# Four conditioned layers on one core: when the later layers' weights are converted, where the base bias is added, and one wait for updates

### What is the reference?

```python
x = x + swiglu_ffn(dynamic_conv1x1(x))            # layer 0: 512 -> 1792 -> 512
x = x + lora_moe(grouped_conv9(x) + ctx + bias)   # layer 1
x = x + bias_moe(dynamic_conv1x1(x))              # layer 2: 64 experts, top 8
x = x + sign_linear(dynamic_conv1x1(x))           # layer 3: 8 experts

def lora_moe(x):                                  # 8 experts, rank 16, top 2
    probs = softmax(x @ W_router.T)
    p, i = top_k(probs, 2);  p = p / sum(p)
    combine = sum(one_hot(i) * p)
    h = einsum('nd,erd->ner', x, A_stack) * combine[..., None]
    return x @ W_base.T + b_base + einsum('ner,eor->no', h, B_stack) * 2.0

def bias_moe(x):
    w, i = top_k(softmax(x @ router_weight.T + router_bias), 8)
    return x * sum(w) + dense(w, i) @ expert_bias

def sign_linear(x):
    r = softmax(x @ gate_w.T)
    return (x * (r @ in_scale)) @ sign(weight).T * (r @ out_scale) + bias
```

### What was edited?

Five edits. ScalarE converts the later layers' weights after its part of layer 1's third group (`g == 2`) instead of ahead of the first, in an unrolled loop. GpSimd adds the base bias tile by tile: groups 0 to 2 once layer 1's weights have landed and group 2 is split, group 3 after its own split. The transfers are reordered: the last `put_back`, `regroup(2)` and `bias(1, 2)` are issued ahead of the later layers' weights. TensorE waits for all updates of `x_all` at the end of a layer 2 group only where another group follows. ScalarE copies the first output scale of layer 3's first group ahead of that group's two first high parts.

```diff
--- before.py
+++ after.py
@@ -366,14 +366,15 @@
                 sp.dma_start(dst[:], A[src]).then_inc(s_weights1, 16)
             regroup(1)
             bias(1, 1)
+            put_back(G - 1)
+            regroup(2)
+            bias(1, 2)
             sp.wait_ge(s_up, G * M)
             for dst, src in ((eb2, "eb2"), (inc3, "inc3"), (outc3, "outc3"), (wsg, "wsg"),
                              (wr2, "wr2"), (rb2, "rb2"), (wr3, "wr3"), (bias3, "bias3")):
                 sp.dma_start(dst[:], A[src]).then_inc(s_weights23, 16)
-            put_back(G - 1)
-            for g in range(2, G):
-                regroup(g)
-                bias(1, g)
+            regroup(3)
+            bias(1, 3)
             for g in range(G):
                 stage(g)
                 bias(2, g)
@@ -467,29 +468,27 @@
                 block_diagonal(0, g)
                 split_c(g)
                 part(g - 1)
+            def base_bias(g):
+                for j in range(g * GT, (g + 1) * GT):
+                    pool.tensor_tensor(x_all[:, j, :], x_all[:, j, :], bbase[:], ALU.add).then_inc(s_base_bias, 1)
+
+            pool.wait_ge(s_weights1, LOADS1)
+            pool.wait_ge(s_parted, NT - GT)
+            for g in range(G - 1):
+                base_bias(g)
             block_diagonal(2, 0)
             part(G - 1)
-
-
-            def base_bias(g):
-                pool.wait_ge(s_weights1, LOADS1)
-                xg = x_all[:, ds(g * GT, GT), :]
-                pool.tensor_tensor(xg, xg, bbase[:].unsqueeze(1).broadcast_to([P, GT, D]),
-                                   ALU.add).then_inc(s_base_bias, 1)
-
             pool.wait_ge(s_parted, NT)
-            base_bias(0)
+            base_bias(G - 1)
             pool.wait_ge(s_weights23, 16 * 8)
             pool.wait_ge(s_w_hi, 4)
             half = P // 2
-            pool.wait_ge(s_base_bias, 1)
+            pool.wait_ge(s_base_bias, NT)
             pool.tensor_tensor(eb_lo[:], eb2[:], eb_hi[:].bitcast(F32), ALU.subtract).then_inc(s_w_lo, 1)
             pool.wait_ge(s_w_lo, 1)
             for n, (w, src) in enumerate(((in_w, inc3), (out_w, outc3))):
                 pool.tensor_tensor(w[half:P], src[half:P], w[half:P].bitcast(F32), ALU.subtract).then_inc(s_w_lo, 1)
                 pool.wait_ge(s_w_lo, n + 2)
-            with pool.Fori(1, G) as g:
-                base_bias(g)
 
 
             def add_scaled(g):
@@ -747,10 +746,10 @@
                     mm(bank(j), wT[:, cols(j)], eb_lo[:], False, True).then_inc(s_product[2], 1)
                 if more:
                     router2(g + 1)
+                    pe.wait_ge(s_x_new[2], GT * (g + 1))
                 else:
                     pe.wait_ge(s_w_hi, 4)
                     router3(0)
-                pe.wait_ge(s_x_new[2], GT * (g + 1))
 
 
             def router3(g):
@@ -895,20 +894,20 @@
             layer0(G - 1, False)
 
 
-            act.wait_ge(s_weights23, 16 * 8)
-            act.wait_ge(s_product[0], G * GT)
-            for dst, src in ((eb_hi, eb2), (in_w, inc3), (out_w, outc3)):
-                copy(dst[:], src[:]).then_inc(s_w_hi, 1)
-            act.activation(sgn[:], wsg[:], ACT.Sign).then_inc(s_w_hi, 1)
-
             def exp(s_ready, s_done, g, width):
                 act.wait_ge(s_ready, g + 1)
                 act.activation(ex[:, :, 0:width], lg[:, :, 0:width], ACT.Exp).then_inc(s_done, 1)
 
-            with act.Fori(0, G) as g:
+            for g in range(G):
                 exp(s_shifted1, s_exp1, g, E1)
                 act.wait_ge(s_hm_turned, g + 1)
                 copy(hmT[:], bank(4)).then_inc(s_hmT, 1)
+                if g == 2:
+                    act.wait_ge(s_weights23, 16 * 8)
+                    act.wait_ge(s_product[0], G * GT)
+                    for dst, src in ((eb_hi, eb2), (in_w, inc3), (out_w, outc3)):
+                        copy(dst[:], src[:]).then_inc(s_w_hi, 1)
+                    act.activation(sgn[:], wsg[:], ACT.Sign).then_inc(s_w_hi, 1)
 
             def scaled(g, j):
                 act.wait_ge(s_c_back, GT * g + j + 1)
@@ -946,9 +945,12 @@
                     act.wait_ge(s_out_scale, GT * g + j + 1)
                     copy(osc[:, j], bank(j)).then_inc(s_osc, 1)
 
+                if g == 0:
+                    out_scale(0)
                 high(0)
                 high(1)
-                out_scale(0)
+                if g > 0:
+                    out_scale(0)
                 high(2)
                 high(3)
                 for j in range(1, GT):
@@ -1121,11 +1123,11 @@
             with dve.Fori(0, G - 1) as g:
                 route1(g)
                 cond1(g + 1)
-                dve.wait_ge(s_base_bias, g + 1)
+                dve.wait_ge(s_base_bias, GT * (g + 1))
                 residual(1, g)
             route1(G - 1)
             cond(2, 0, SPARING)
-            dve.wait_ge(s_base_bias, G)
+            dve.wait_ge(s_base_bias, NT)
             residual(1, G - 1)
 
 
```

### What did one profiled run look like?

One profiled execution on the slowest core, in us unless ns is written; L12 is line 12 of the kernel. 1 busy time (PEld: TensorE's weight loads), 2 busy tenths in 40 slices (PEclk: granted clock), 3 DMA queues, 4 the chain that ended last, 5 costly groups with the idle time before them and its releaser, 6 DMA issues.

```text
span 586.3 us, 7216 instructions
## 1 busy us (share of the span) xinstructions
PE 548.1 (93%) x2689; PEld 420.5 (72%) x2689; DVE 260.2 (44%) x529; ACT 133.9 (23%) x230; POOL 189.4 (32%) x164
## 2 busy tenths in 40 slices
PE   7999999999999999999999995269999999989996
PEld 5788888888888888888888752035545589966884
DVE  4532245422227222253222340492526277887775
ACT  5322223222223222232222200310101022224332
POOL 2699981200004000012000000870000025478986
PEclk9999999999999999999999998589999999999999
DMA  8498130590001300003140099193681035111312
GB/s 298 152 421 305 29 91 0 123 181 0 0 0 55 106 0 0 0 1 89 27 101 1 0 121 237 48 120 41 81 151 18 14 111 137 28 19 18 126 70 111
DMA packets 84211, 50.32 MB, mean 86 GB/s; under 512 B 69600, under 2 KB 74464, under 8 KB 83424
## 3 DMA queue, kind: packets, MB, share of 16 engines
q1 hardware_dynamic: 82096, 38.97, 30.3%
q0 software_dynamic: 2016, 11.01, 5.2%
q10 hardware_dynamic: 80, 0.08, 0.0%
HBM read 31.93 MB, written 8.62 MB: 69 GB/s over the span
## 4 chain that ended last, share of the span: by engine, by line
PE 80%; DVE 7%; issue 7%; DMA 2%; POOL 1%; ACT 1%; SPq 0%; DVEq 0%; POOLq 0%
PE ps L548 80%; DMA xs<-in_x 2%; DVE cT L961 1%; POOL x_all L500 1%; DVE xs L961 1%; DVE c_lo L961 1%; DVE rest L1143 1%; DVE lg L961 1%; DVE t L961 0%; DVE c_lo_odd L961 0%; ACT c_hi L850 0%; DVE m L1139 0%; PE ps L732 0%; DVE rest L961 0%; PE ps L694 0%
## 5 line engine op out<-in xcount | busy, mean ns | idle before, releaser
L548 PE MATMUL ps<-c_lo,wl 128*128 128x512 f32 x448 | 173.0, 390 | 0.3 <-POOL c_lo L421 0.3
L548 PE MATMUL ps<-c_hi,wl 128*128 128x512 f32 x448 | 173.1, 390 | 0.2
L961 DVE TENSOR_TENSOR hff<-silu,ps 128x512 f32<-128x512 f32 x56 | 38.5, 688 | 164.5 <-PE ps L548 164.4
L548 PEld LDWEIGHTS ps<-c_lo,wl 128*128 128x128 f32 x448 | 84.1, 188 | 18.7 <-POOL c_lo L421 0.7
L548 PEld LDWEIGHTS ps<-c_hi,wl 128*128 128x128 f32 x448 | 84.1, 188 | 18.1 <-ACT c_hi L850 0.8
L548 PE MATMUL ps<-wl,h_hi 128*128 128x512 f32 x224 | 87.6, 391 | 0.0
L548 PE MATMUL ps<-wl,h_lo 128*128 128x512 f32 x224 | 87.2, 389 | 0.0
L961 DVE TENSOR_TENSOR h_lo<-hff,h_hi 128x512 fp32r<-128x512 f32 x56 | 44.8, 799 | 39.1 <-ACT h_hi L850 39.1
L421 POOL TENSOR_TENSOR c_lo<-cT,c_hi 128x512 fp32r<-128x512 f32 x8 | 10.7, 1342 | 157.7 <-ACT c_hi L850 157.7
L850 ACT ACTIVATE h_hi<-hff 128x512 fp32r<-128x512 f32 x56 | 35.4, 632 | 112.5 <-DVE hff L961 112.5
L884 ACT ACTIVATE silu<-ps 128x512 f32<-128x512 f32 x56 | 33.5, 598 | 116.4 <-PE ps L548 116.4
(11 more groups left out here) (163 smaller groups left out, 649.9 us busy)
## 6 DMA issues: line engine op xcount, KB each, us to landing
wl<-in_wl POOLq DMA_DIRECT2D x14, 768.0 KB, 10.1
stg<-y_dram SPq DMA_DIRECT2D x64, 128.0 KB, 5.1
xs<-in_x SPq DMA_DIRECT2D x4, 1024.0 KB, 8.1
x_all<-in_x SPq DMA_DIRECT2D x1, 4096.0 KB, 14.7
y_dram<-prod SPq DMA_DIRECT2D x16, 256.0 KB, 2.2
xs<-x_all SPq DMA_DIRECT2D x4, 1024.0 KB, 4.9
out_x<-x_all SPq DMA_DIRECT2D x16, 256.0 KB, 2.0
bias_bc<-bias_dram SPq DMA_DIRECT2D x15, 256.0 KB, 5.3
```

What stands on the lines that cost most here:

```text
L548: return pe.matmul(o, l, r, start=start, stop=stop)
L961: return dve.tensor_tensor(o, a, b, op)
```

### How fast was the old version?

| what | before |
|---|---|
| time, median of 3 runs | 588.41 us (588.16 to 588.94) |
| the profiled execution | 588.53 us, span 586.3 us |
| TensorE busy (matmul) | 548.1 us, 93% |
| VectorE busy | 260.2 us, 44% |
| GpSimd busy | 189.4 us, 32% |
| ScalarE busy | 133.9 us, 23% |
| mean granted clock of TensorE | 0.98 |
| chain that ended last | PE 80%, DVE 7%, issue 7%, DMA 2% |

### Faster or slower?

Change in run time: -5.0%.

| what | before | after |
|---|---|---|
| time, median of 4 runs | 588.67 us (588.16 to 589.56) | 559.5 us (559.13 to 560.19) |
| span of the profiled execution | 586.3 us | 557.6 us |
| TensorE busy | 548.1 us, 93% | 543.6 us, 97% |
| mean granted clock | 0.98 | 1.0 |

The ratio is 0.9504, 95% interval 0.9488 to 0.9521: 29.2 us faster. The predicted time was 561.5 us, 558.5 to 565.5.

The account below looks back on a forecast made before the run. TensorE was taken to bound the kernel. From 588.4 us, less 27.2 (first round) and 1.3 (layer 3), plus 1.6 (allowance for GpSimd additions), the forecast was 561.5 us, range 558.5 to 565.5.

Parts of the forecast that it names:

- TensorE stands still once: Layer 1's first group: TensorE's only standstill where the change acts is 17.4 us for hm, and it goes.
- a sequel of that wait: First group: slow cT additions beside GpSimd's long base additions, one 5.0 us against 0.68, go with the wait for hm.
- the first round priced as a whole: Layer 1's router products: first round 52.7 us, each later one 25.5 us; gain 27.2 us.
- the clock of 0.56: TensorE's stretch around the wait for hm: the lowered granted clock of 0.56 goes with the wait.
- hm early enough: Layer 1's first group: exponential at about 348 us, hm at about 354, before TensorE asks, so the wait goes.
- the order of the transfers holds nothing back: Next group's strips and bias issued before the late weights: the new order was expected to hold back nothing.
- the start of layer 3: Layer 3 starts 1.3 us earlier by the dropped wait; the swapped copy gives about nothing.
- the allowance of 1.6 us: First layer and first round: 1.6 us taken off the gain for GpSimd additions now beside VectorE's work.
- The prediction's way to a slower kernel: First layer: twelve tile additions hold up VectorE, each costing TensorE 2.4 us, 29 in all; about 590 us; slower 0.02.

### Why the time fell, and where the prediction was right or wrong

**The main cause.** In the kernel before, ScalarE's program had the conversion of the later layers' weights, with its wait for their transfers, ahead of the first exponential of layer 1. The exponential's input lay ready at 346.4 us and the exponential ran at 371.3 us. TensorE waited 17.4 us for the routed product (`hm`) behind it, ahead of the next group's convolution:

```profile
371.30 0.23 ACT L906 ACTIVATE ex<-lg 128x32 f32<-128x32 f32 x1
...
377.05 5.39 PE L548 MATMUL ps<-stg,wconv 128*64 128x512 f32 x12 [17.41 <-DVE hm L961]
```

A round is the time from the end of one group's router products to the end of the next group's. Moving the conversion, with the base bias already added by tiles in the first layer, shortened the first round of layer 1 from 43.7 to 25.6 us, and the kernel from 579.1 to 561.3 us. That is 18 of the 29 us. What was dear is the wait for the transfers: 3.5 us of other ScalarE work and a table load put ahead of the exponential left the first round as long as without them, 25.95 us.

**The second cause.** GpSimd's three base additions of a whole group (4.8 us each) ran beside VectorE's additions into cT, the operand of the router products, and TensorE waited 5.5 us more for these. In the kernel before:

```profile
377.68 14.34 POOL L477 TENSOR_TENSOR x_all<-x_all,bbase 128x2048 f32 x3 [0.37 <-POOL out_w L489]
...
381.41 6.26 DVE L961 TENSOR_TENSOR cT<-tr,bias_bc 128x512 f32<-128x512 f32 x2
...
388.83 4.35 DVE L961 TENSOR_TENSOR cT<-tr,bias_bc 128x512 f32<-128x512 f32 x2
...
393.23 5.42 PE L548 MATMUL ps<-war,cT 128*128 128x136 f32 x32 [5.45 <-DVE cT L961]
```

Adding the base bias by tiles in the first layer, with all else as before, took the kernel from 588.9 to 579.1 us, though the wait for the routed product was still 16.7 us; the first round lost 9.0 us. The same tiles in the old place gave 5.6 us of these. The prediction had this too, but it said that TensorE stands still once, and called the slow cT additions a sequel of that wait. They aren't one: they go even where the wait stays.

**Right: the first round priced as a whole.** The prediction took 52.7 us for the first round of layer 1 and 25.5 us for each later one, and a gain of 27.2 us. The trace after has 25.7 us, a gain of 27.1 us. The pieces of the kernel before add up: 17.4 us of wait for the routed product, 2.5 us of the convolution at a lower clock (5.39 us for 12 records against 2.91), 5.5 us of wait for cT, 1.4 us of router products at a lower clock (5.42 against 3.97), 26.8 us in all. Adding the waits alone would have come to 22.9 us. The prediction named the clock of 0.56 while TensorE stood idle; what cost time was the clock of 0.50 from 377 to 381 us, behind the wait, and again from 393 to 396 us. An experiment shows the surcharge apart from this change: holding the exponential back until TensorE waited 6.5 us cost 8.9 us.

**Right: hm early enough.** Forecast for 354 us, it was there at 348.8 us. The exponential needed no table load at that point, as that had moved into ScalarE's idle time (334.53 us), and VectorE's routing chain took 3.1 instead of 5.4 us without GpSimd beside it. Neither changed the time, as TensorE asks only at 358.7 us. With 3.5 us of other ScalarE work and a table load ahead of the exponential `hm` was done at 354.8 us, and TensorE asked for it at 359.8 us.

**Right: the order of the transfers holds nothing back.** It gives nothing either: with the old order the first round was 25.55 us, with the new one 25.7 to 26.0 us in the three kernels with an early enough exponential.

**Wrong in size: the start of layer 3.** The forecast was that the dropped wait for all updates gives its full 1.3 us. The two edits there (the wait dropped, and the copy of the first output scale moved forward) gave 0.7 to 0.8 us together, by the time from layer 1's last router product to the end in eight traces; the medians don't resolve it (561.4 us with both undone, 561.2 us in a kernel that has both). What each gives alone was not run. TensorE lost waits of 1.3 and 1.0 us and got back 0.6 and 0.5 us for operands that ScalarE and GpSimd prepare in turn: by ScalarE's order of work the copy moved forward puts the others back.

**Wrong in size: the allowance of 1.6 us for GpSimd's additions beside VectorE.** It was set for the first layer and the first round. In the first layer the additions cost nothing: from the first slice to the first router product it is 321.9 us in the kernels before and after. They do hold VectorE up, as its timeline in the changed kernel shows, but only in one of its two operations for each slice:

```profile
300.52 0.69 DVE L963 TENSOR_TENSOR hff<-silu,ps 128x512 f32<-128x512 f32 x1 [3.37 <-PE ps L547]
301.90 1.65 DVE L963 TENSOR_TENSOR h_lo<-hff,h_hi 128x512 fp32r<-128x512 f32 x1 [0.70 <-ACT h_hi L849]
305.96 0.69 DVE L963 TENSOR_TENSOR hff<-silu,ps 128x512 f32<-128x512 f32 x1 [2.41 <-PE ps L547]
```

Three of the `h_lo` subtractions take 1.65 to 1.69 instead of 0.69 us, and VectorE's idle time before its next product shrinks from 3.36 to about 2.4 us. That slack takes it all. The prediction's way to a slower kernel, 2.4 us of TensorE's time for each tile addition (half of 5.0 us is 2.5), therefore cost 0. In the first round the additions cost 0.1 to 0.4 us: one VectorE pair beside them took 2.9 to 3.2 us in place of 1.25, and the round 25.7 to 26.0 us in place of 25.55.

**Not of the change: 0.9 us.** The profiled execution after began its first slice 0.9 us earlier, before any changed line. Start-ups spread over 1.1 us in eight traces of eight kernels, so this looks like chance. With 27.1, 0.7 and 0.9 the sum is 28.7 us, the difference of the spans; the prediction's net gain was 26.9 us. The 1.8 us between them are 1.6 us of allowance and 0.9 us of start-up, less 0.6 us at the start of layer 3 and 0.1 us in the round.

### What carries over to other kernels?

An engine's program is a queue: work that waits for a late transfer belongs behind everything that doesn't need it, and the exponential of 0.2 us behind it may be what the matrix engine waits for. Price a stall by comparing the stalled round with an undisturbed one of the same loop, since the waits alone leave out what the lowered clock costs afterwards (4 of 27 us here). Edits can depend on each other: here GpSimd's later base additions stood behind a wait for the conversions, and VectorE's work on the third group stood behind those additions, so by the order of the programs the late conversion alone would have locked up; the bias had to go first (this was read from the programs and not run).

### What did the runs show of the hardware?

A GpSimd addition holds up a VectorE operation with both inputs in SBUF, for about as long as the GpSimd one lasts, and not one with an input in PSUM. Beside 4.8 us additions a cT addition (both inputs in SBUF) took 5.0 us against 0.68; beside 1.3 us additions `h_lo` (both in SBUF) took 1.65 us against 0.69, while `hff` (one in PSUM) stayed at 0.69. Operations with a single SBUF input were held up as well. In the kernel before, a small copy of 128x8 took 1.20 us against 0.17, and it ended 0.03 us after the GpSimd addition beside it (368.64 to 373.14 us):

```profile
371.97 1.20 DVE L1105 COPY t<-m 128x8 f32<-128x8 f32 x1
```

A multiplication of 128x4 by a constant took 0.90 us against 0.17 beside a GpSimd subtraction of 1.3 us. The Trainium skill, page "SBUF — State Buffer", section "Who interferes with whom", has the rule for the first two: a VectorE instruction with two SBUF inputs contends with a GpSimd instruction that reads SBUF, and one with at most one SBUF input doesn't, outside VectorE's modes with two ports. The traces agree for `cT`, `h_lo` and `hff`; which mode the copy and the multiplication ran in, no trace shows.

In the kernel with 3.5 us of ScalarE work put ahead of the first exponential, the table load between them took 1.28 us, and the exponential began right behind it (350.15, then 351.44 us). The Trainium skill, page "ScalarE: Activation LUTs", section "What ACT_TABLE_LOAD costs", gives about 1283 ns, where the trace agrees, and a drain of some 1380 ns more for each switch. No such gap is in this timeline: the load starts 0.02 us after the activation before it has ended. The measurement decides, and 1.3 us was its cost here.

Behind TensorE's 17.4 us of idle time in the kernel before, the granted clock was 0.50 from 377 to 381 us, its lower level (1.2 GHz), and the 12 records of the convolution took 5.39 us against 2.91 at the full clock. Behind 6.5 us of idle time, with the exponential held back by 14 us of other ScalarE work, they took the same 5.39 us. Behind 17.2 us (the base bias in tiles in its old place) they took 5.14 us, and behind 16.7 us (in tiles in the first layer) only 4.31 us. So the cost, 1.4 to 2.5 us, does not follow the length of the wait.
